# Routing the last groups of tokens at another place, in a trunk of attention and expert layers

### Which function is being tuned?

```python
# layer 0 (layer 3 alike, without expert biases, with the other gelu)
scores = x @ wr + br
expert_id = argmax(scores)
h = gelu(einsum('bsh,ehf->ebsf', x, w1) + b1)
y = einsum('ebsf,efh->ebsh', h, w2) + b2
out = einsum('ebsh,bse->bsh', y, one_hot(expert_id))
...
# layer 2
logits = silu(xt @ rw1 + rb1) @ rw2 + rb2
_, idx = top_k(logits, 2)
w = softmax(where(mask_of(idx), logits, -inf))
h = silu(einsum('nd,edh->enh', xt, we1) + be1)
eo = einsum('enh,ehd->end', h, we2) + be2
y = xt + einsum('ne,end->nd', w, eo)
```

### What does the change do?

It places the routing of the last groups at other points in each engine's program, cuts statistics and numbering of tiles into functions of their own, sends half 1's scatters of L0m and L3m together, puts table loads ahead of the stage waits, and signals the end of L2f2 ahead of the second half's sort and gates.

```diff
# Routed (layout)
-        self.first_scatter = 4 if k == 1 else 1
+        self.first_scatter = 2 if k == 1 else 1
# TensorE, feed_forward, L2f2
             tokens_turned_for(N, 3)
             hidden(2, range(FC))
-            hidden(3, range(FC))
-            routed_half(N.then, 0)
+            tokens_turned(R, 0)
+            tokens_turned(R, 1)
+            router_hidden(R, 0)
+            router_hidden(R, 1)
+            logits(R, (0, 1))
+            hidden(3, range(2))
+            sort_half(R, 0)
+            hidden(3, range(2, FC))
             contract(2)
-            sort_half(N.then, 0)
             contract(3)
-            routed_half(N.then, 1)
-            sort_half(N.then, 1)
+            tokens_turned(R, 2)
+            tokens_turned(R, 3)
+            router_hidden(R, 2)
+            router_hidden(R, 3)
+            logits(R, (2, 3))
             end()
+            sort_half(R, 1)
             return
# TensorE, routed
         load_experts(0)
         begin()
+        if R.k == 1:
+            tokens_turned(R, 3)
         turn_chunk(0)
+        if R.k == 1:
+            logits(R, (3,))
+        else:
+            load_experts(1)
         for tile in range(HALVES * NT + 2):
-            if R.k == 1 and tile == 0:
-                tokens_turned(R, 3)
             if R.k == 1 and tile == 1:
-                logits(R, (3,))
-            if R.k == 1 and tile == 3:
                 sort_half(R, 1)
-            if tile == NT:
+            if R.k == 1 and tile == NT:
                 load_experts(1)
# ScalarE, attention, dense, feed_forward, routed
+        table_loaded(ACT.Exp)
         begin()
-        table_loaded(ACT.Exp)
...
# ScalarE, feed_forward, L2f2
+            gelus(2, range(FC))
+            act.activation(K.table_of[:, len(STAGES):], K.col("half"), ACT.Silu)
+            sem.wait_ge(K.affine_split, N.affine0 + NG)
+            tokens_turned(R, 0)
+            tokens_turned(R, 1)
+            router_hidden(R, 0)
+            router_hidden(R, 1)
+            gelus(3, range(FC))
+            tokens_turned(R, 2)
+            tokens_turned(R, 3)
+            router_hidden(R, 2)
+            router_hidden(R, 3)
+            end()
+            gates()
+            return
# ScalarE, routed
         if R.k == 1:
-            tokens_normed(R, 3)
+            tokens_turned(R, 3)
         turn_chunk(0)
+        if R.k == 2:
+            load_experts(1)
# VectorE, dense: group 3's statistics and scaling
+            if b == B + 3:
+                last_stats(A, 3, batches_of(3)[:-1])
...
         end()
-        tokens_stats(A.then, 3)
+        last_stats(A, 3, batches_of(3)[-1:])
+        scale_last(A.then, 3)
...
+    def last_stats(A, g, batches):
+        for b in batches:
+            sem.wait_ge(*K.emptied_at((A.name, "out", b)))
+            ins = dve.bn_stats(K.stats[:, b, :], A.residual[:, b, :])
+        ins.then_inc(K.stats_done, stats.one())
+
+    def scale_last(R, g):
+        sem.wait_ge(K.stats_done, stats.n)
+        for b in batches_of(g):
+            ins = dve.bn_aggr(K.moments[:, b, :], K.stats[:, b, :])
+        ins.then_inc(K.moments_ready, norms.one())
+        sem.wait_ge(K.rstd_ready, norms.n)
+        for i, b in enumerate(batches_of(g)):
+            ins = dve.tensor_scalar(R.tokens(g)[:, i, :], K.x[:, b, :], K.moments[:, b, 0:1], K.rstd[:, b:b + 1],
+                                    ALU.subtract, ALU.mult)
+        ins.then_inc(K.tokens_normed, 1)
# VectorE, feed_forward, L2f2
+            tokens_scaled(R, 0)
+            tokens_scaled(R, 1)
             layer_tokens(N, 3)
-            tokens_scaled(R, 0)
-            hidden(2)
-            tokens_scaled(R, 1)
-            hidden(3)
+            split_hidden(2, range(FC))
+            route(R, (0, 1))
+            sort_half(R, 0)
+            split_hidden(3, range(FC))
             source_added(2)
             source_added(3)
-            route(R, (0, 1))
             contract(2)
             tokens_stats(R, 2)
-            sort_half(R, 0)
             contract(3)
             tokens_stats(R, 3)
+            number_tiles(R, 0)
             tokens_scaled(R, 2)
             tokens_scaled(R, 3)
             route(R, (2, 3))
+            gates_apart()
+            end()
             sort_half(R, 1)
+            number_tiles(R, 1)
             gates()
-            end()
             return
# VectorE, routed
         if R.k == 1:
-            shift_of(3, routed_norm[name, 3])
             keep_moments(R, 3)
         turn_chunk(0)
+        if R.k == 1:
+            route(R, (3,))
+            sort_half(R, 1)
...
-            if R.k == 1 and tile == 0:
-                route(R, (3,))
-            if R.k == 1 and tile == 2:
-                sort_half(R, 1)
+            if R.k == 1 and tile == 1:
+                number_tiles(R, 1)
# GpSimd, feed_forward, L2f2
-            prepare_sort(N.then)
+            rstd(slice(0, 128), group(2))
+            rstd(slice(0, 128), group(3))
+            prepare_sort(R)
+            rstd(slice(0, 128), group(0))
+            rstd(slice(0, 128), group(1))
+            pool.memset(K.ended[:, :], 0.0).then_inc(K.stage_done, stages.one())
+            scatter(R, 0, range(0, 6), [0])
+            rstd(slice(0, 128), group(2))
+            scatter(R, 0, range(6, 8), [0])
+            rstd(slice(0, 128), group(3))
+            scatter(R, 0, range(0, 8), [1])
+            return
...
-            rstd(slice(0, 128), group(2))
-            scatter(N.then, 0, range(HB // 2), [0])
-            rstd(slice(0, 128), group(3))
-            scatter(N.then, 0, range(HB // 2, HB), [0])
-            scatter(N.then, 0, range(HB), [1])
-            return
# GpSimd, routed
         for result in range(HALVES * NT):
-            beside = R.first_scatter + 2 * result + 1
-            after = first_sent + 4 * max(0, result - len(scatters) // 2) // 5
-            sent.setdefault(max(result + 4, beside if beside < first_sent else after), []).append(result)
+            sent.setdefault(max(result + 4, first_sent + 4 * result // 5), []).append(result)
 
         for tile in range(HALVES * NT + 2):
-            if R.first_scatter <= tile < R.first_scatter + len(scatters):
+            if R.k == 1 and tile == R.first_scatter:
+                scatter(R, 1, range(HB))
+            if R.k > 1 and R.first_scatter <= tile < R.first_scatter + len(scatters):
                 tile_begun(tile)
```

More of the change, by code:

```diff
@@ L1389, in feed_forward @@
             tokens_turned_for(N, 1)
[L1390 to L1396, removed]
         if N.then is not None:
+            R = N.then
             hidden(0, range(FC))
@@ L2083, in feed_forward @@
         name = N.name
+        table_loaded(ACT.Gelu)
         begin()
-        table_loaded(ACT.Gelu)
         def rounded_hidden(g, c):
@@ L2110, in interpolands_of, with gelus @@
             act.activation(y1, knot, ACT.Gelu, bias=K.col("knot", 1)).then_inc(K.interpolands, interpolands.one())
+        def gelus(g, columns):
+            for c in columns:
+                key = (name, "h", g, c)
+                sem.wait_ge(K.filled, K.fill[key])
+                if g >= 2:
+                    sem.wait_ge(K.filled, K.fill[name, "y", g - 2])
+                act.activation(N.HF[g % 2][:, c, :], bank_of(key), N.act_fn,
+                               bias=K.col(N.b1, c)).then_inc(K.emptied[K.turn[key]], 1)
         def hidden(g):
@@ L2125, in hidden @@
                     continue
[L2126 to L2131, removed]
+                gelus(g, (c,))
+        if N.then is not None:
+            R = N.then
+            layer_tokens(N, 1)
+            gelus(0, range(FC))
+            normed(name, N.source, 2)
+            gelus(1, range(FC))
+            layer_tokens(N, 2)
+            normed(name, N.source, 3)
+            layer_tokens(N, 3)
+            gelus(2, range(FC))
[13 more added lines that the diff above has]
+            return
         if N.pwl:
@@ L2141, in feed_forward @@
                 hidden(g)
-                if not N.pwl and (g == 1 or g == 2 and N.then is None):
+                if not N.pwl and 1 <= g < NG - 1:
                     layer_tokens(N, g + 1)
@@ L2145, in feed_forward @@
                     normed(name, N.source, g + 2)
-                if N.then is not None and g == 1:
-                    layer_tokens(N, 3)
             if N.next is not None and g == (NG - 1 if N.pwl else NG - 2):
@@ L2159, in feed_forward @@
             rounded_result(NG - 1)
[L2160 to L2168, removed]
         end()
@@ L2224, in routed @@
             load_experts(0)
+        table_loaded(R.act_fn)
         begin()
-        table_loaded(R.act_fn)
         if R.k == 1:
-            tokens_normed(R, 3)
+            tokens_turned(R, 3)
         turn_chunk(0)
+        if R.k == 2:
+            load_experts(1)
         for tile in range(HALVES * NT + 2):
-            if R.k == 1 and tile == 0:
-                tokens_turned(R, 3)
-            if R.b1 is not None and tile == NT:
```

(36 more changed lines are left out.)

### What does the profiler show before the change?

How to read it: one execution, slowest core, us unless ns; L and a number is a source line. 1 busy time by engine, 2 the same in 40 slices (tenths; PEclk the granted TensorE clock), 3 DMA queues, 4 the chain that set the end, 5 groups by cost and what they waited for, 6 DMA issues and landing times. The chain is left out here.

```text
span 1103.1 us, 35909 instructions
## 1 busy us (share of the span) xinstructions
PE 875.5 (79%) x14340; PEld 665.2 (60%) x14340; DVE 821.3 (74%) x2248; ACT 707.8 (64%) x1469; POOL 576.1 (52%) x600
## 2 busy tenths in 40 slices
PE   2888678789999755689998799998569967886786
PEld 1567567646777534346676567775458944665675
DVE  4787766888878699589885877768566767888654
ACT  4798456776555665577757777667146755885453
POOL 3475834656657346255464433123542547778375
PEclk9999769989999978799999989999779985987688
DMA  5155134241111100110001000000033231102120
GB/s 142 47 162 71 47 104 124 59 84 41 31 31 31 35 24 10 43 45 13 4 4 50 2 3 4 4 4 1 27 97 114 75 78 34 48 32 71 50 72 21
DMA packets 63584, 53.48 MB, mean 48 GB/s; under 512 B 14480, under 2 KB 51859, under 8 KB 63293
## 3 DMA queue, kind: packets, MB, share of 16 engines
q1 hardware_dynamic: 57196, 41.95, 14.3%
q0 software_dynamic: 4544, 8.43, 2.5%
q10 hardware_dynamic: 1683, 0.81, 0.3%
HBM read 34.53 MB, written 17.24 MB: 47 GB/s over the span
## 5 line engine op out<-in xcount | busy, mean ns | idle before, releaser
L1583 ACT ACTIVATE area<-psum 128x512 bf16<-128x512 f32 (+2 forms) x164 | 86.1, 537 | 76.7 <-PE psum L786 31.5
L2315 DVE TENSOR_TENSOR area<-psum,area 128x512 bf16<-128x512 f32 (+3 forms) x156 | 92.5, 619 | 28.2 <-ACT area L1583 26.7
L1765 ACT ACTIVATE area<-psum 77x1024 f32<-77x1024 f32 (+1 forms) x96 | 97.5, 1016 | 24.6 <-PE psum L939 14.0
L3134 DVE TENSOR_TENSOR area<-area 128x512 bf16<-128x512 f32 x106 | 75.3, 715 | 44.3 <-ACT area L2201 30.5
L1492 PE MATMUL psum<-xT_hi,moe 128*128 128x128 bf16 x848 | 99.2, 228 | 3.7 <-DVE xT_lo L2315 1.9
L1510 PE MATMUL psum<-moe,area 128*128 x424 | 86.9, 285 | 0.4 <-DVE area L3134 0.3
L1492 PE MATMUL psum<-xT_lo,moe 128*128 128x128 bf16 x424 | 85.1, 229 | 0.0
L3414 POOL TENSOR_TENSOR area<-area 128x640 bf16<-128x640 f32 x64 | 79.1, 1255 | 10.0 <-ACT area L2021 10.0
L3244 POOL TENSOR_SCALAR rstd<-moments 128x4 f32<-128x4 f32 (+1 forms) x49 | 18.8, 383 | 121.3 <-DVE moments L2300 121.0
L1492 PEld LDWEIGHTS psum<-xT_hi,moe 128*128 x848 | 76.8, 103 | 8.3 <-issue 5.1
L2456 DVE TENSOR_REDUCE negm<-psum 128x4 bf16<-128x512 f32 (+1 forms) x128 | 68.7, 578 | 16.5 <-PE psum L896 16.1
(11 more groups left out here) (288 smaller groups left out, 3044.8 us busy)
## 6 DMA issues: line engine op xcount, KB each, us to landing
stage<-in_w_L0m SPq DMA_DIRECT2D x16, 256.0 KB, 2.8
area<-sorted_in SPq DMA_DIRECT2D x16, 256.0 KB, 3.5
sorted_out<-area SPq DMA_DIRECT2D x16, 256.0 KB, 2.7
stage<-in_w_L2m SPq DMA_DIRECT2D x16, 256.0 KB, 2.6
stage<-in_w_L3m SPq DMA_DIRECT2D x16, 256.0 KB, 2.5
sorted_in<-area SPq DMA_DIRECT2D x2, 1472.0 KB, 7.6
stage<-in_w_L2a SPq DMA_DIRECT2D x8, 320.0 KB, 3.1
wide_rows<-area SPq DMA_DIRECT2D x2, 960.0 KB, 10.7
```

The source lines that it names most:

```text
L1583: ins = act.activation(out, bank, ACT.Copy)
L1765: act.activation(A.PF[n % 4][0:A.L, :].rearrange("p (k n) -> p k n", k=2), K.ST[0:A.L, 2 * half:2 * half + 2, :], ACT.Exp, scale=A.scale). ...
L2315: ins = dve.tensor_tensor(out, bank, high, ALU.subtract)
L3134: dve.tensor_tensor(R.HL[u], R.HF[u], upper(R.HF[u]), ALU.subtract).then_inc(K.tile_split, tiles.one())
```

### How fast was the old version?

| what | us |
|---|---|
| time, median of 3 (range) | 1104.02 (1103.33 to 1105.12) |
| the profiled execution's own time, its span | 1104.8, 1103.1 |
| PE, DVE, ACT, POOL busy | 875.5, 821.3, 707.8, 576.1 |
| mean granted TensorE clock, share of full speed | 0.896 |
| L0m, half 1: first and last scatter issued | 160.66, 174.65 |
| L2m, half 0: first and last of 16 scatters issued | 783.28, 804.06 |
| L2m, first tiles loaded | 809.32 |
| L3m, half 1: first and last scatter issued | 1044.08, 1057.65 |
| last send of results issued | 1096.60 |

### Faster or slower?

Run time went down by 1.2%.

The kernel after took 1091.15 us (median; 1088.34 to 1091.2) against 1104.02 us: a ratio of 0.9881, with a 95% interval of 0.9838 to 0.9925. The forecast was 1088.5 us, between 1082 and 1096. Run again beside the later experiments it took 1088.0 us against 1103.07 us, a ratio of 0.9867 (0.9841 to 0.9892). The profiled execution itself took 1091.2 us, with a span of 1089.5.

A forecast was written before the change was run, and what follows sets the result against it. TensorE's waits for tokens scattered and loaded back in three routed layers were taken as the bound; 10.6 us from first and last plus 5 us from the top-two layer made 15.6: 1088.5 us, 8 times in 10 between 1082 and 1096.

The forecast's parts named there:

- The two missing waits: First and last routed layer: TensorE idles ahead of the second half's first tile; removing that gives 5 us each.
- an earlier route and a denser train of scatters: Last routed layer: first scatter some 4 us sooner, eight in a burst taking 10 us instead of 13.6.
- The clock's microsecond: First and last routed layer: TensorE's clock stays up, 1 us gained in each.
- The price of routing first: First and last routed layer: tile 1 now waits for the last group's route, 0.7 us lost in each.
- The term that came out smaller: Top-two layer: 16 scatters bound it; train ends 3 us sooner, with register loads and clock 5 us gained.
- The start: Top-two layer: routing ahead of four 2.44 us activations and sorting before 1.9 us of work starts the train 4 us sooner.
- The length: Top-two layer: two rstd steps inside the scatter train cost 1 us more than before.
- The register loads: Top-two layer: register loads moved from mid-layer save 1.21 us, and perhaps 1 us of low clock behind them.
- The other microsecond: Top-two layer: perhaps 1 us of low clock behind the mid-layer register loads, saved by moving them.
- The strongest objection: Late second-half statistics and table reloads make the top-two layer's first tile wait, others lose their gain: about 1107 us; slower 0.02.
- Moving the table loads ahead of the waits: Table loads placed ahead of the stage waits: gives about nothing.
- the prediction's rival: Reloading activation tables between Silu and Gelu helps delay the second route: about 1107 us; chance of slower 0.02.

### Why was the prediction right?

**The two missing waits are the main cause.** In the first and last routed layer (one expert for each token) TensorE stood idle for 4.9 and 5.5 us ahead of the second half's first tile, until the last group's tokens were scattered and loaded back. TensorE's wait in the first layer of the kernel before, and its row behind the wait in the last:

```profile
PE psum L1469 <- DMA area<-sorted_in: 4.9, 1, 4.9
```

```profile
1062.99 1.09 PE L1469 MATMUL psum<-wide,area 128*128 128x128 f32 x4 [5.49 <-DMA area<-wide_rows]
```

The kernel after has neither wait. The prediction took about 5 us for each, 1 us each for the clock and 0.7 us off each for a later start: 10.6 us. With all of the change but the top-two layer's part the kernel took 0.9880 times as long as before (0.9860 to 0.9901), 13.2 us less. From the end of the stage before to the last tile the first layer went from 73.5 us (mean of three traces with the old order) to 68.3 (mean of seven), the last from 63.2 to 56.9 (means of three and six): 5.2 and 6.3, 11.5 us in all. The step held, in its timing too: in the last layer the first scatter is issued 13.4 us behind the stage's start instead of 17.3, the 4 us of the forecast.

**Both halves of it were needed in the last layer.** The prediction added an earlier route and a denser train of scatters. Tried apart: with the early route and the scatters still mixed with sends, 4.1 of the 5.5 us of waiting are there again, the layer is 1.9 us shorter than before and the kernel took 0.9899 of the time; with the burst and the late route 1.9 us of waiting are left, the layer is 3.7 us shorter and the kernel took 0.9969. Together they shorten it by 6.3 us. Eight scatters took 9.6 us to issue with nothing between them and 13.6 to 14.8 us with sends between.

In the first layer, which has no sends there, the early route alone gave all of the gain (67.8 us in one trace).

**The clock's microsecond came out unevenly.** The prediction added 1 us a layer, since TensorE's clock wouldn't fall behind the wait. In the last layer it was 0.77 for 10 us before, which costs 2.3 us against full speed, and is 1.00 now. From the first to the fifteenth tile that layer takes 24.0 us instead of 32.0 (means of six and three traces); the missing wait explains 5.5 of the 8.0 us, and the rest is about what the clock cost. So the term was too small there, which is most of why this layer gained more than forecast. In the first layer the clock also falls with the new order, at another place (0.82 to 0.84 from 163 to 173 us), and what it gave there isn't separated.

**The price of routing first was right.** It was put at 0.7 us a layer, as tile 1 would wait for the last group's route. The first tile comes 8.4 us behind the end of the stage before instead of 7.4 in the first routed layer, and 7.8 instead of 6.8 in the last, which the forecast didn't mention. But the logits no longer stand between it and tile 1, which follows 2.59 us later instead of 2.92, with a wait of 0.8 us for the route in it. Tile 1 so starts 0.7 us later than before. A kernel with the first tile put back ahead of the routing started it at least 2.1 us sooner in the first layer and 1.3 in the last, and took 0.9899 of the time, against 0.9867 for the change as it is: the route's work then stands among the tiles, and no gain shows.

**The term that came out smaller is the top-two layer's.** It was put at 5 us: a scatter train that starts 4 us sooner and is 1 us longer, and 2 us from register loads moved out of the middle. With that part alone the kernel took 0.9965 (0.9944 to 0.9987), 3.9 us less; that interval still holds the 5. By the traces, from the entry of the feed forward ahead of it to its last tile, it is 2.9 us (143.1 us, mean of four with the old order, against 140.2, mean of five with the new).

- The start: the train begins 3.6 us sooner on average (36.3, of four traces, to 32.7, of six without filling), close to the 4 us forecast (four activations that take 2.44 us together, and 1.9 us of VectorE). But each order varies by over 4 us; without one trace of 39.4 us the old order's mean is 35.3 and the gain 2.6. With TensorE's clock at 1.00 in the router it is 34.8 and 35.0 us with the old order and 30.4 with the new, in one trace.
- The length: 2.0 us more, not 1. The train takes 22.8 us instead of 20.8, as the two steps on GpSimd for groups 2 and 3 now both stand between scatters. This is the step that was mis-sized.
- The register loads: 2.0 us (76.1 from first to last tile, against 78.1 with them put back), as forecast, but for another reason than forecast. The 1.21 us that the prediction read are a part of the stop, in the chain of waits; TensorE's own gap there was 1.77 us before, and 1.77 in the kernel with the loads put back. The other microsecond was to come from a low clock behind the stop. The clock was 0.75 there in the trace of before, and 1.00 in the kernel with the loads put back, and yet the tiles took 77.9 and 78.1 us. So the right sum is in part luck.

With a start 3.6 us sooner that makes 3.6 us, with 2.6 us sooner 2.6; the 2.9 us of the whole stretch lie between.

**The strongest objection was nearer than the time shows.** The prediction's way to the other side was that the second half's statistics, now behind six and eight scatters, and table reloads delay the second route until the top-two layer's first tile waits for it. VectorE's numbering of half 1's tiles, which needs that route, was done 7.1 us ahead of the first tile before, and 2.4 us ahead in the kernel after, and TensorE's register loads stand in those 2.4 us. With one step instead of two inside the train it became 0.8 us shorter, but the first tile came 1.0 us later behind it, 2.3 us behind the numbering. So the slack is used up, and a shorter train alone gains nothing.

**What made that layer's start vary is in part TensorE's clock.** The new order leaves two gaps of 0.96 us ahead of the float32 router, where the old one has gaps of 1.19 and 0.8. In the profiled execution the granted clock fell to 0.50 there, and the router's two steps took 6.55 us; with bf16 matrices in the gaps the clock stayed at 1.00 and they took 3.93. The trace of before had 1.00 there, two other traces of the old order 0.50 to 0.72 in parts of it, so this isn't the new order's alone. On whole times the filling wasn't worth a difference that can be told (0.9860 against 0.9867).

**Moving the table loads ahead of the waits gave nothing**, as forecast: alone, 1.0010 (0.9994 to 1.0026). Nor did the router's switches between Silu and Gelu cost the gain, as the prediction's rival had it. Such a load takes 1.28 us, and the new order has one more ahead of the last four activations and one more in the second half's router; the first half's train of scatters waits for neither. The Trainium skill ("ScalarE: Activation LUTs", section "What ACT_TABLE_LOAD costs") gives 1283 ns for the load and about 1380 ns for a drain with it, 2.66 us a switch. This case's rows agree with the first; no drain shows behind it, as the next activation starts 0.01 us after the load ends (760.76 + 1.28 us, then 762.05).

**The sum.** 15.6 us were forecast, 12.9 and 15.1 us were measured in two sets of runs (differences of medians); 5.2 + 6.3 + 2.9 = 14.4 us by stretches of the traces. Of the 13.6 us between the two profiled spans, 2.9 arose in the first dense stage, where kernels without the change's code ended just as early (137.2 to 137.3 us) and one with it as late (140.9), so that part was chance in the trace of before. Within the measured spread of a few us, that the sum came so close is also luck: the small terms erred both ways.

### What carries over to other kernels?

Where a consumer idles for the last of a train of small DMAs, the first issue and the spacing both count: move the producer's step up and take other issues out of the train, and look at what the train in turn holds up in its queue. A gap in a chain of waits can be shorter than the engine's own gap: read both before a term is priced. Put short serial steps outside the train, since each costs its length there, and load what only a later phase needs (registers) where the engine waits anyway. When a stage's start differs between two traces, measure stages from their own start and compare a third kernel that leaves the stage alone before crediting the change.

### What did the runs show of the hardware that was not expected?

- Two gaps of 0.96 us with float32 matrices between and behind them were followed by a granted clock of 0.50 from 764 to 772 us; the same stretch with eight bf16 matrices of 512 columns in the gaps stayed at 1.00, in four of four kernels. In other executions with the same gaps the clock fell for a shorter time (four) or not at all (one).
- The first dense stage ended at 140.8, 137.3 and 137.2 us in three traces of the same code. In the late one, eight of TensorE's 512-column matrices from 27.3 us on took 3.62 us, in the other two 1.90. In two kernels that differ there by the table loads alone it was 3.62 and 140.9 us, and 3.28 and 139.0.
- 23 register loads on TensorE cost the stream of tiles 2.0 us, of which 1.77 us are a stop.
- Eight indirect scatters with nothing between them are issued 1.28 us apart (0.97 us busy, 0.30 us idle) and land some 2.2 us behind their issue. With a weight load and other transfers beside it, one took 3.98 us to land.
